# Hypergraph stage as one flat loop of 256 turns, with its preparation and output in single-bank steps, and a Chebyshev stage that interleaves its first hop

**Trace summary.** How to read it: one execution, slowest core, us unless ns; L and a number is a source line. 1 busy time by engine, 2 the same in 40 slices (tenths; PEclk the granted TensorE clock), 3 DMA queues, 4 the chain that set the end, 5 groups by cost and what they waited for, 6 DMA issues and landing times. The chain is left out here.

```text
span 3347.8 us, 64746 instructions
## 1 busy us (share of the span) xinstructions
PE 2809.4 (84%) x26735; PEld 1383.6 (41%) x26735; DVE 2487.3 (74%) x2756; ACT 2000.7 (60%) x2680; POOL 1839.9 (55%) x1396
## 2 busy tenths in 40 slices
PE   3676776776775699999999999999999849689997
PEld 2432432433332244444444444444444437455443
DVE  4596795795895688989899998989899620320898
ACT  0495585584684578878787887878788621120111
POOL 0395495594594466777767677777766532210000
PEclk7789888888887799999999999999999969869999
DMA  4000000000000300202020020202001030220000
GB/s 160 7 1 5 9 1 7 6 0 6 6 0 14 84 2 2 33 2 37 2 37 2 2 37 2 37 2 37 2 2 21 6 100 1 60 55 0 3 10 13
DMA packets 170359, 67.89 MB, mean 20 GB/s; under 512 B 155490, under 2 KB 164962, under 8 KB 170082
## 3 DMA queue, kind: packets, MB, share of 16 engines
q1 hardware_dynamic: 170082, 63.96, 9.0%
HBM read 49.26 MB, written 14.68 MB: 19 GB/s over the span
## 5 line engine op out<-in xcount | busy, mean ns | idle before, releaser
L1274 DVE CUSTOM_DVE_ANT_0 g_tile<-g_ps_s,g_fence 128x1024 f32<-128x1024 f32 x576 | 705.2, 1224 | 161.0 <-PE g_ps_s L971 100.0
L1286 DVE STREAM_TRANSPOSE g_turned<-g_tile 128x1024 f32<-128x1024 f32 x576 | 714.5, 1241 | 14.2 <-POOL g_tile L1234 13.4
L1234 POOL TENSOR_TENSOR g_tile<-g_tile,g_row_inv 128x1024 f32<-128x1024 f32 x360 | 682.4, 1896 | 28.2
L647 POOL TENSOR_TENSOR h_weighted<-h_elu,h_coef 128x1024 f32<-128x1024 f32 x256 | 610.5, 2385 | 135.2 <-DVE h_elu L622 105.6
L1101 ACT ACTIVATE g_tile<-g_tile,g_least 128x1024 f32<-128x1024 f32 x576 | 656.9, 1142 | 38.0 <-DVE g_least L1274 37.1
L971 PE MATMUL g_ps_s<-g_x_fold,g_query 64*128 64x512 f32 x2048 | 579.7, 644 | 16.2 <-DVE g_least L1274 15.1
L1228 POOL TENSOR_TENSOR g_row_inv<-g_row_sum,g_minus_one 128x1 f32<-128x1 f32 x576 | 318.0, 555 | 463.0 <-ACT g_tile L1101 461.8
L1002 PE MATMUL g_ps_m<-g_turned,g_x_value 32*64 32x256 f32 x16384 | 523.3, 382 | 0.0
L1002 PEld LDWEIGHTS g_ps_m<-g_turned,g_x_value 32*64 32x64 f32 x16384 | 334.4, 131 | 285.5 <-issue 225.9
L583 PE MATMUL h_ps_c<-h_hT_high,h_pick 128*128 128x512 f32 x512 | 249.1, 487 | 176.9 <-DVE h_gate_h L612 61.8
L622 DVE SCALAR_TENSOR_TENSOR h_elu<-h_ps_m,h_reluv 128x1024 f32<-128x1024 f32 x256 | 313.4, 1224 | 32.2 <-ACT h_ps_m L638 9.1
(11 more groups left out here) (308 smaller groups left out, 4134.9 us busy)
## 6 DMA issues: line engine op xcount, KB each, us to landing
g_x_value<-x SPq DMA_DIRECT2D x32, 256.0 KB, 6.1
g_h_value<-g_hidden SPq DMA_DIRECT2D x32, 256.0 KB, 5.8
a_adj<-in_adj SPq DMA_DIRECT2D x8, 512.0 KB, 7.6
adjT<-a_adjT SPq DMA_DIRECT2D x8, 512.0 KB
h_adjT<-adjT SPq DMA_DIRECT2D x1, 4096.0 KB, 15.7
g_graph<-in_adj SPq DMA_DIRECT2D x1, 4096.0 KB
c_adjT<-adjT SPq DMA_DIRECT2D x1, 4096.0 KB, 13.0
k_adjT<-adjT SPq DMA_DIRECT2D x1, 4096.0 KB
```

Of the source, the lines that this page charges most:

```text
L647: nc.gpsimd.tensor_tensor(weighted[(j % 2) * QUADS + g][:, :], elu1[i % 2][:, :], coef[:, :], ALU.mult).then_inc(f["h_w_ready"], 1)
L1234: nc.gpsimd.tensor_tensor(tile[k][:, :], tile[k][:, :], row_inv[k][:, :].broadcast_to([P, N]), ALU.mult).then_inc(e["g_scaled_pool"], 1)
L1274: nc.vector.tensor_tensor_reduce(out=tile[k][:, :], in0=ps_s[n % 2][:, :], in1=fence[:, i, :], scale=1.0, scalar=-LOWEST, op0=ALU.add, op1 ...
L1286: nc.vector.transpose(turned[index(u) % 2][:, :, i, :], tile[n % SLOTS][:, :].rearrange("p (m n) -> p m n", n=ROWS)).then_inc(e["g_turned" ...
```

**Starting point.**

| what | value |
| --- | --- |
| runs | 3347.5, 3350.61, 3351.45 us |
| profiled execution | 3349.94 us, its span 3347.8 us |
| PE busy in the span | 2809.4 us (84%) |
| DVE busy | 2487.3 us (74%) |
| ACT busy | 2000.7 us (60%) |
| POOL busy | 1839.9 us (55%) |
| L647 POOL, product with the coefficients | 256 of 2385 ns |
| L622 DVE, elu | 256 of 1224 ns |
| L583 PE, spread, first fp32r part | 512 of 487 ns |

**Task.**

```python
# layer 0, hypergraph attention (64 edges)
h = x @ W
s = leaky_relu(h @ a_node, 0.2)
alpha = softmax(where(H.T > 0, s[:, None, :], NEG), axis=-1)
agg = einsum('ben,bnf->bef', alpha, h)
beta = sigmoid((h @ a_gn)[:, None, :] + (agg @ a_ge)[:, :, None])
all_he = elu(beta[..., None] * h[:, None] + (1.0 - beta[..., None]) * agg[:, :, None])
industry = einsum('nm,bmf->bnf', adj / deg, x @ W_ind)
attn_scores = lambda f: tanh(f @ fcW + fcb) @ av
coefs1 = softmax(where(H > 0, attn_scores(elu(agg))[:, None, :], NEG), axis=-1)
g = einsum('bne,benf->bnf', coefs1, all_he)
pair = stack([industry, g], axis=2)
out = einsum('bnk,bnkf->bnf', softmax(attn_scores(pair), axis=-1), pair)
x = layernorm(x + out)
# layer 3, Chebyshev graph convolution (D = 16)
apt = softmax(relu(E @ E.T), axis=1)
x_g = [x, adj @ x, 2 * adj @ (adj @ x) - x, apt @ x]
out = einsum('bnki,nkio->bno', x_g, weights(E)) + bias(E)
x = layernorm(x + out)
```

**Modification.** The four pairs' three blocks become one block without inner barriers: a flat loop of 256 turns. Behind the work of a turn each engine may do one step of the next pair's preparation (`setup_at`), of this pair's convolution (`convolve_at`) or of the last pair's output and layer norm (`post_at`), at fixed turns. To find room in PSUM the steps work on half rows in two single banks (`ps_a`, `ps_b`), and the spread has one tile of two banks instead of two, so that it waits for the shift of the turn before. The spread itself becomes four plain fp32 matmuls on 64 x 64 quarters of the array. The masks are one addition of -1e30, the node scores come from x and the product of W and the vectors, the copies hT of h, the leaky relu and the squares use other engines, and five full-width operations of a pair go from VectorE to GpSimd. `add_four` adds its two bank halves in different turns. The first pair's preparation stands alone before the loop, the last pair's output alone behind it.

In the Chebyshev layer the embeddings are held twice, on rows 0 to 15 and 32 to 47, the two halves of a similarity block come from the two row groups, and the first hop of block t - 3 is issued behind the similarity of block t.

```diff
-        pick = sb("h_pick", [P, C, P], F32R)
+        pick = sb("h_pick", [P, C, EDGES])
...
-        hT_high = sb("h_hT_high", [P, N], F32R)
-        hT_rest = sb("h_hT_rest", [P, N], F32R)
...
-        ps_c = [ctx.enter_context(nc.psum_tensor(f"h_ps_c{k}", [P, N], F32)) for k in range(2)]
+        ps_c = ctx.enter_context(nc.psum_tensor("h_ps_c", [P, N], F32))
+        ps_e = ctx.enter_context(nc.psum_tensor("h_ps_e", [P, N], F32))
         ps_g = ctx.enter_context(nc.psum_tensor("h_ps_g", [P, N], F32))
-        ps_m = ctx.enter_context(nc.psum_tensor("h_ps_m", [P, N], F32))
+        ps_a = ctx.enter_context(nc.psum_tensor("h_ps_a", [P, HN], F32))
+        ps_b = ctx.enter_context(nc.psum_tensor("h_ps_b", [P, HN], F32))
...
+        def own_bank(s, h):
+            return ps_b if s == 0 and h == 1 else ps_a
+        def post_bank(r, h):
+            return ps_a if r == LAST and h == 1 else ps_b
...
+                    if i == 31:
+                        pool.wait_ge(e["h_c_max"], s + 1)
+                        nc.gpsimd.tensor_tensor(rows, rows, max2[:, :].unsqueeze(2).broadcast_to([P, 2 * NT, EDGES]), ALU.subtract).then_inc(e["h_c_shifted"], 1)
+                    if i == 37:
+                        pool.wait_ge(e["h_c_inv"], s + 1)
+                        nc.gpsimd.tensor_tensor(rows, rows, inv2[:, :].unsqueeze(2).broadcast_to([P, 2 * NT, EDGES]), ALU.mult).then_inc(e["h_c_ready"], 1)
+                    if i == 52:
+                        pool.wait_ge(e["h_gate_tanh"], 2 * (s + 1))
+                        nc.gpsimd.tensor_scalar(beta[s % 2][:, :], beta[s % 2][:, :], 0.5, 0.5, ALU.mult, ALU.add).then_inc(e["h_beta_ready"], 1)
...
+                    if i == 6:
+                        pool.wait_ge(e["h_g_ready"], r + 1)
+                        pool.wait_ge(e["h_ind_copied"], 2 * (r + 1))
+                        if r >= 1:
+                            pool.wait_ge(e["h_oT_ready"], 2 * r)
+                        nc.gpsimd.tensor_tensor(outT[:, :], gT[:, :], indT[r % 2][:, :], ALU.subtract).then_inc(e["h_gap_ready"], 1)
+                    if i == 54:
+                        pool.wait_ge(e["h_mean_ready"], r + 1)
+                        nc.gpsimd.tensor_tensor(y, y, mean[:, :].unsqueeze(2).broadcast_to([P, 2 * NT, C]), ALU.subtract).then_inc(e["h_centred"], 1)
+                    if i == 60:
+                        pool.wait_ge(e["h_var_ready"], r + 1)
+                        if r == 0:
+                            pool.wait_ge(e["h_half_ready"], 4)
+                        nc.gpsimd.tensor_tensor(rstd[:, :], var[:, :], minus_half[:, :], ALU.pow).then_inc(e["h_rstd_ready"], 1)
+                    if i == 61:
+                        pool.wait_ge(e["h_rstd_ready"], r + 1)
+                        nc.gpsimd.tensor_tensor(y, y, rstd[:, :].unsqueeze(2).broadcast_to([P, 2 * NT, C]), ALU.mult).then_inc(e["h_y_done"], 1)
...
+                    if i == 0 or i == 2:
+                        turn_x(s, i // 2)
+                    if i == 4 or i == 8:
+                        node_scores(s, (i - 4) // 4)
+                    if i == 12:
+                        node_rows(s, 0, W_diag, (e["h_s_leaky"], 2 * (s + 1)), e["h_rows_ready"])
+                    if i == 14:
+                        node_rows(s, 1, W_diag, (e["h_rows_copied"], 2 * s + 1), e["h_rows_ready"])
+                    if i == 16 or i == 18:
+                        turn_alpha(s, (i - 16) // 2)
...
+                CONVOLVED = {0: 1, 2: 1, 3: 2, 4: 1, 6: 1, 7: 2, 11: 2, 12: 1, 14: 1, 15: 2, 16: 1, 18: 1}
+                def convolve_at(p, i):
+                    first = sum(n for at, n in CONVOLVED.items() if at < i)
+                    for step in range(first, first + CONVOLVED.get(i, 0)):
+                        h, t = divmod(step, NT)
+                        if step == 0:
+                            pe.wait_ge(e["h_irows_copied"], 2 * (p + 1))
+                            if p >= 2:
+                                pe.wait_ge(e["h_y_ready"], 2 * (p - 1))
+                        if step == NT:
+                            pe.wait_ge(e["h_ind_copied"], 2 * p + 1)
+                        mm = nc.tensor.matmul(ps_b[:, :], ind_rows[:, t, :], adjT[:, t, half_cols(h)], start=(t == 0), stop=(t == NT - 1))
...
+                def spread(turn):
+                    p = turn // C
+                    if turn % C == 0:
+                        pe.wait_ge(e["h_hT_copied"], 2 * (p + 1))
+                    if turn >= 1:
+                        pe.wait_ge(e["h_shift_ready"], turn)
+                    for m in range(2):
+                        for k in range(2):
+                            mm = nc.tensor.matmul(ps_c[lane(k), half_cols(m)], pick[lane(m), feature(turn), :], hT[p % 2][k][lane(m), :],
+                                                  start=True, stop=True, tile_position=(m * C, k * C))
+                    mm.then_inc(e["h_spread_ready"], 1)
+                def add_four(at, m):
+                    p, j = divmod(at, PER_QUAD)
+                    pe.wait_ge(e["h_w_ready"], QUADS * (at + 1))
+                    if j == 0:
+                        pe.wait_ge(*((e["h_g_ready"], p) if p else (e["h_deg_used"], 1)))
+                    for g in range(QUADS):
+                        mm = nc.tensor.matmul(ps_g[g * QUAD:(g + 1) * QUAD, half_cols(m)], collect[:, j, :],
+                                              weighted[(at % 2) * QUADS + g][:, half_cols(m)], start=(j == 0), stop=(j == PER_QUAD - 1),
+                                              tile_position=(0, g * QUAD))
+                    if m == 1:
+                        mm.then_inc(e["h_added"], 1)
...
+                BEHIND = (7, 9)
+                for turn in range(TURNS):
+                    p, i = divmod(turn, C)
+                    spread(turn)
+                    for m in range(2):
+                        if turn >= BEHIND[m] and (turn - BEHIND[m]) % QUADS == 0:
+                            add_four((turn - BEHIND[m]) // QUADS, m)
+                    if p < LAST:
+                        setup_at(p + 1, i)
+                    convolve_at(p, i)
+                    if p >= 1:
+                        post_at(p - 1, i)
...
+                    if i == 30:
+                        dve.wait_ge(e["h_se_ready"], s + 1)
+                        nc.vector.tensor_tensor(coef_rows, fence_rows[:, :, :].unsqueeze(2).broadcast_to([P, NT, 2, EDGES]),
+                                                ps_a[:, 0:P].rearrange("p (k e) -> p k e", k=2).unsqueeze(1).broadcast_to([P, NT, 2, EDGES]),
+                                                ALU.add).then_inc(e["h_c_added"], 1)
+                    if i == 31:
+                        dve.wait_ge(e["h_c_added"], s + 1)
+                        nc.vector.tensor_reduce(max2[:, :], rows, AX.X, ALU.max).then_inc(e["h_c_max"], 1)
+                    if i == 37:
+                        dve.wait_ge(e["h_c_exp"], s + 1)
+                        link(nc.vector.tensor_reduce(sum2[:, :], rows, AX.X, ALU.add))
+                        nc.vector.reciprocal(inv2[:, :], sum2[:, :]).then_inc(e["h_c_inv"], 1)
...
+                def shift(turn):
+                    p = turn // C
+                    dve.wait_ge(e["h_spread_ready"], turn + 1)
+                    if turn >= 3:
+                        dve.wait_ge(e["h_exp_ready"], turn - 2)
+                    if turn % C == 0:
+                        dve.wait_ge(e["h_beta_ready"], p + 1)
+                        dve.wait_ge(e["h_agg_rows"], 2 * (p + 1))
+                    nc.vector.scalar_tensor_tensor(shifted[turn % 3][:, :], ps_c[:, :], agg[p % 2][:, feature(turn):feature(turn) + 1], beta[p % 2][:, :],
+                                                   ALU.subtract, ALU.mult).then_inc(e["h_shift_ready"], 1)
...
+                for turn in range(TURNS):
+                    p, i = divmod(turn, C)
+                    if turn >= 2:
+                        dve.wait_ge(e["h_w_ready"], turn - 1)
+                    dve.wait_ge(e["h_relu_ready"], turn + 1)
+                    dve.wait_ge(e["h_exp_ready"], turn + 1)
+                    nc.vector.scalar_tensor_tensor(elu1[turn % 2][:, :], ps_e[:, :], 1.0, reluv[turn % 2][:, :],
+                                                   ALU.min, ALU.add).then_inc(e["h_elu_ready"], 1)
+                    if turn + 2 < TURNS:
+                        shift(turn + 2)
+                    if p < LAST:
+                        setup_at(p + 1, i)
+                    convolve_at(p, i)
+                    if p >= 1:
+                        post_at(p - 1, i)
...
-                            nc.tensor.matmul(ps_c[i % 2][:, cols], pick[:, feature(i), :], hT_high[:, cols], start=True, stop=False)
-                            mm = nc.tensor.matmul(ps_c[i % 2][:, cols], pick[:, feature(i), :], hT_rest[:, cols], start=False, stop=True)
-                        mm.then_inc(f["h_spread_ready"], 1)
...
-        batch_pair(0, first=True)
```

(166 more changed lines are left out.)

892 lines of the change are left out of this document (425 added, 467 removed).

**Estimate beforehand.** VectorE was taken to set the pace of a hypergraph turn, with waits along a chain between loops. 3350 - 177 - 25 - 22 + 51 = 3177 us; predicted 3175 us, 3120 to 3245 us in 8 of 10 cases.

**Outcome.** New time over old: 0.947, so faster.

The changed kernel took 3169.66 us (3168.99 to 3175.47, 4 runs) against 3349.16 us before (3347.5 to 3351.45, 4 runs), a ratio of 0.947 with a 95% interval of 0.945 to 0.948. The profiled execution of the changed kernel is the longest of its four, 3175.47 us; its span is 3173.6 us where that of before was 3347.8 us, 174.2 us shorter.

A forecast was written before the change was run, and what follows sets the result against it.

The forecast's parts named there:

- the first preparation: First pair's preparation, 105 us with its loads: loses the convolution and the late waits, about 25 us less.
- Chebyshev: Chebyshev layer: the two similarity halves, 3.77 us a block, run together and the first hop fills waits; about 22 us less.
- the 51 us that the loop was to lose: Hypergraph loop: mean turn 0.2 us longer over 256 turns, 51 us back.
- The last output: Last pair's output behind the hypergraph loop: claimed to stay, with no saving.
- Filling the gaps between the loops: Three gaps between hypergraph loops: each 87 us becomes some 23 us of VectorE work and 5 us of collisions; 177 us less.
- What VectorE would shed: Gaps between loops: of VectorE's 34.91 us, about 12 us go to GpSimd and ScalarE or vanish.
- The price of the single spread tile: Hypergraph turns: four quarters, about 1.1 us at full clock, just miss 1.25 us with handovers; twice that at lower clock.
- a small collision: Steps moved behind the turns: 5 us of collisions on ScalarE and TensorE for each gap.
- The slower side: Quarters only in pairs or mostly low clock: spread 2.3 us, turn 3.7 us, 307 us more, 3433 us; slower 0.05.

**Why the prediction was right.**

The forecast was 3175 us and the kernel took 3169.66 us. The mechanism, waits between the loops filled by the turns of another pair, was the right one, and its terms came out near what their stretches did: -126 us for the loop region against -136.4 us, -25 us for the first preparation against -20.2 us, -22 us for Chebyshev against -19.1 us. Not every step behind them held: the cause given for the 51 us that the loop was to lose was wrong. And the total came within 6 us with some luck: the loop region gave 10.4 us more than forecast, the first preparation and Chebyshev 7.7 us less, and the last output took 1.4 us more.

**Filling the gaps between the loops.** This is the main cause of the outcome. Before, 87 us between two loops held 34.91 us of VectorE's work, in a chain that went from engine to engine; after, the same steps run behind the turns of another pair. The loop region went from 900.8 to 764.4 us, -136.4 us; the forecast was 177 us off and 51 us back, -126 us. That the overlap does it is shown directly: with the same steps in the same banks done in one piece between two turns of each pair, the region took 971.7 us and the kernel 3378.23 us, slower than before the change. The chains of these steps were 279.7 us long there and the turns around them 692.0 us; behind the turns the steps cost 764.4 - 692.0 = 72.4 us. Neither the missing barriers nor the rewritten steps give time by themselves: in one piece, a preparation with an output took 94 to 96 us, longer than the 83.1 us from the last elu to the next pair's first elu before the change.

**What VectorE would shed.** The prediction took about 12 us of a gap's work off VectorE, 36 us over three gaps. Its busy time in the region fell by 24.6 us. The work did go: without the shifts and elus, VectorE's instructions of the region add up to 91.5 us before the change and to 57.9 us with the steps in one piece, 33.6 us less. Behind the turns they add up to 69.5 us, because some became longer. The two that blend the output and the masked maximum took 8.2, 8.5 and 7.2 us for four instructions each, three of them in the region, where at 1.23 us each they would take 4.9 us, 9.1 us more in all; a small one of 128 x 64, three times in the region, took about 1.2 us instead of 0.23 us, 2.9 us more. They run beside GpSimd there, as the last section shows.

**The price of the single spread tile.** This is the step that failed, in its cause. The prediction held that at full clock four quarters of 1.1 us and the handovers just miss the 1.25 us between two shifts, that the clock would be as low as before, and that an average turn would be 0.2 us longer, 51 us in all. At full clock the spread took 1.09 us and the turns 2.50 us, with no wait. The loop by itself, with no other steps behind its turns, took 662.5 us with one tile and 646.5 us with two: the tile costs about 16 us there and not 51 us. Of VectorE's 20.6 us of waits for the spread in that loop, 15.3 us come where the spread ran at the lower clock, up to 1.99 us long, and most of the rest right behind such a turn. The clock was also higher than assumed, 0.95 over the region against 0.86 before. Why is not shown. It is not simply that TensorE was busier: in the loop by itself it was busy for 427 of 662.5 us at a granted clock of 0.95, in the first loop before the change for 117.75 of 161 us at 0.87.

**What the 51 us were instead.** VectorE did wait 46.3 us for spreads in the changed kernel, which is why the sum held: by luck, as the cause was another. By the rows 27.4 us of it came from something that the prediction had only as a small collision: with one tile TensorE can't run ahead, so a step that stands in its queue in front of a spread can come straight onto VectorE's path. TensorE has 1.41 us free in a turn, and two convolution matmuls take 1.98 us. With 14 of the 16 convolution matmuls of a pair left out the waits fell to 25.3 us and the region from 764.4 to 747.4 us. The 15.3 us at spreads that ran at the lower clock stayed (15.6 us). What a second tile would save with the steps in place is not measured: they need its banks.

**The first preparation.** 25 us were forecast, 20.2 us came. The convolution is gone from it (it runs behind the turns now), but the weights landed later: VectorE's first use of them is at 53.76 us, it was at 46.61 us. From there to the first shift it is 63.1 us, it was 90.4 us. Whether the later landing is what the forecast lacked was not tried.

**The last output.** It was forecast to stay, and went from 46.0 to 47.4 us.

**Chebyshev.** 22 us were forecast; the layer's span fell by 19.1 us, and with the old layer put back the kernel took 3188.8 us, 19.1 us more. The two row groups ran at the same time: 3.77 us became 2.08 us, both at the lower clock. The wait put down to issue moved with the branch, from ahead of the first hop (5.48 us) to ahead of the first similarity block (7.49 us), and so took back 2.0 us at most. Where the rest of the 2.9 us that are missing went stays open.

**The slower side.** It needed quarters that run only in pairs, 2.3 us, or a clock that is mostly low. Neither came: the quarters took 1.09 us together. The Trainium skill, in TensorE: Matmul & The Clock Gate, section "Part 3: Packing small matmuls — row/col tiling", says that matmuls on different tiles of the array run concurrently. The trace agrees for fp32 and quarters of 64 x 64: four of them over 512 columns took 1.09 us together, and one matmul of 512 columns on the whole array 1.12 us.

**What to carry to other kernels.**

A loop that one engine fills to 95% can still take in a chain that runs over all engines, if each engine has its steps in fixed turns and the chain is long in waits and short in work: 280 us of chain cost 72 us here. Count the waits first, and then the bound engine's own share of the steps. When room for it is made by giving up a second buffer, look at what else stands in the producer's queue: not the transfer alone but the steps in front of it must fit into the gap. Here the gap was 1.41 us: one convolution matmul of 1.12 us by itself cost nothing, two in one turn, 1.98 us, made VectorE wait 0.50 us and more. Spreading them one to a turn is what this suggests; it was not run.

**What the runs showed of the hardware.**

VectorE instructions of 128 x 1024 with two inputs in SBUF took 1.95 to 2.42 us while GpSimd's product ran, and 1.23 us without it: with the same steps in one piece, where no GpSimd instruction overlaps them, each took 1.22 or 1.23 us. VectorE in the changed kernel, the blend of the third pair in the loop and that of the last pair behind it, without GpSimd:

```profile
822.44 2.33 DVE L863 SCALAR_TENSOR_TENSOR h_outT<-h_d_tanh,h_outT 128x1024 f32<-128x1024 f32 x1
...
905.52 1.23 DVE L863 SCALAR_TENSOR_TENSOR h_outT<-h_d_tanh,h_outT 128x1024 f32<-128x1024 f32 x1 [14.16 <-ACT h_d_tanh L722]
```

and GpSimd at the first of these times:

```profile
821.31 2.38 POOL L393 TENSOR_TENSOR h_weighted<-h_elu,h_coef 128x1024 f32<-128x1024 f32 x1 [0.19 <-DVE h_elu L928]
```

GpSimd's product ends at 823.69 us, and VectorE's instruction, begun at 822.44 us, ends 1.08 us after that: about the time that it takes alone. The shift and the elu, each with one input in PSUM, kept their 1.28 and 1.22 us beside the same products. The Trainium skill, in SBUF — State Buffer, section "Who interferes with whom", says that a VectorE instruction with two SBUF inputs contends with a GpSimd instruction that reads SBUF, that the port pair they share is an exclusive lock, and that the order of issue decides which of the two waits. The trace agrees: GpSimd's product was first, and VectorE's instruction took 2.33 us against 1.23 us.

The granted clock was low where the steps ran as a chain. In two such pieces, each matmul waiting for another engine, it was 0.57 and 0.64 of full speed, between the levels of 1.2 and 2.4 GHz and nearer the lower; with the same steps behind the turns it was 0.93 and 0.97 over the first two pairs. Within such a piece a hidden-layer matmul (two records) took 2.08 us, and the same kind 1.12 us 9 us later, when the clock had risen (0.99 from 577 to 592 us). So a chain's own matmuls can take almost twice their time on top of its waits. Between two loops before the change the clock was 0.84 over the 87 us, so there was less of this to gain there. Why the loop before the change had 0.87 and the loop by itself 0.95 was not tried.

What the 7.49 us of issue ahead of the first similarity block are was not tried: no run leaves out the register load and the branch. A wait of this kind stands where the branch is in three kernels: 7.49 us ahead of the first block in the changed one, 5.48 us ahead of the first hop before, and 5.13 us there with the old layer put back.
